# Layer norm sums on ScalarE and an earlier combination in a graph and experts kernel

## The edit

VectorE's bn_stats and bn_aggr of the second layer norm go. In their place ScalarE makes the sum of the row (Identity with an accumulated output), GpSimd makes the negated mean of it, ScalarE makes the sum of the squared differences, and GpSimd makes the reciprocal root as before. On TensorE the transposes move from behind the second similarity group to behind the first, the combination from behind the third to behind the second, and the transpose of w behind the combination. On ScalarE and GpSimd the steps are put in another order. The renaming of buffers and semaphores is cut.

```diff
@@ -117,8 +117,10 @@
         x_cur = sb("x_cur", [P, 2, D])
         lhs4 = sb("lhs4", [P, 4, P])
         r1 = sb("r1", [P, D])
-        st6b = sb("st6b", [P, 6])
-        mvb = sb("mvb", [P, 2])
+        junk = sb("junk", [P, D])
+        x1_sum = sb("x1_sum", [P, 1])
+        neg_mean = sb("neg_mean", [P, 1])
+        square_sum = sb("square_sum", [P, 1])
         veps = sb("veps", [P, 1])
         rstd = sb("rstd", [P, 1])
         shift = sb("shift", [P, 1])
...
@@ -407,15 +410,21 @@
                 pool.tensor_tensor(x1[:, bass.ds(t, 1), :].rearrange("p o d -> p (o d)"), r1[:], x_cur[:, b],
                                    ALU.add).then_inc(x1_ready, 1)
 
+            def mean_of(t):
+
+                at_least(pool, x2_ready, t)
+                wait_apart(pool, sum_ready, t + 1, apart_pool)
+                pool.tensor_scalar(neg_mean[:], x1_sum[:], -1.0 / D, None, ALU.mult).then_inc(mean_ready, 1)
+
             def rstd_of(t):
 
-                at_least(pool, x2_ready, t)
-                wait_apart(pool, mv_ready, t + 1, apart_pool)
-                pool.tensor_scalar(veps[:], mvb[:, 1:2], EPS, UP ** -2, ALU.add, ALU.mult).then_inc(veps_step, 1)
+                wait_apart(pool, squares_ready, t + 1, apart_pool)
+                pool.tensor_scalar(veps[:], square_sum[:], UP ** -2 / D, EPS * UP ** -2, ALU.mult,
+                                   ALU.add).then_inc(veps_step, 1)
                 wait_apart(pool, veps_step, 2 * t + 1, apart_pool)
                 pool.tensor_tensor(rstd[:], veps[:], neg_half[:, 0:1], ALU.pow).then_inc(veps_step, 1)
                 wait_apart(pool, veps_step, 2 * t + 2, apart_pool)
-                pool.tensor_scalar(shift[:], mvb[:, 0:1], rstd[:], -1.0, ALU.mult, ALU.mult).then_inc(rstd_ready, 1)
+                pool.tensor_tensor(shift[:], neg_mean[:], rstd[:], ALU.mult).then_inc(rstd_ready, 1)
 
             def low_of_x2t(t):
 
@@ -440,16 +449,17 @@
             def step(i, b, live):
                 if live(-1):
                     fall_top(i - 1)
-                if live(4):
-                    mask_part(i + 4, b)
                 if live(0):
                     pairs(i, b)
                 if live(2):
                     residual(i + 2, b)
+                    mean_of(i + 2)
                 if live(-1) and live(0):
                     weigh(i - 1)
                 if live(2):
                     rstd_of(i + 2)
+                if live(4):
+                    mask_part(i + 4, b)
                 if live(-1) and live(0):
                     normalise_weights(i - 1)
                     sum_heads(i - 1)
@@ -470,6 +480,7 @@
             rstd_of_x(3)
             low_of_x(2)
             residual(0, 0)
+            mean_of(0)
             rstd_of(0)
             low_of_x2t(0)
             pool.wait_ge(mask_rest, 3)
@@ -536,6 +547,17 @@
                 at_least(act, x1_ready, t)
                 act.activation(r1[:], ob_ps, ACT.Relu, scale=1.0 / UP).then_inc(r1_ready, 1)
 
+            def sum_of(t):
+
+                wait_apart(act, x1_ready, t + 1, apart_act)
+                act.activation(junk[:], x1[:, bass.ds(t, 1), :].rearrange("p o d -> p (o d)"), ACT.Identity,
+                               accum_out=x1_sum[:]).then_inc(sum_ready, 1)
+
+            def squares_of(t):
+                wait_apart(act, mean_ready, t + 1, apart_act)
+                act.activation(junk[:], x1[:, bass.ds(t, 1), :].rearrange("p o d -> p (o d)"), ACT.Square,
+                               bias=neg_mean[:], accum_out=square_sum[:]).then_inc(squares_ready, 1)
+
             def normalise(t):
 
                 at_least(act, tp2_done, t)
@@ -595,34 +617,40 @@
                     keep_sim(i + 1, 1 - b, 0)
                 if live(2) and not (type(i) is int and i == -1):
                     mean(i + 2, b)
+                if live(2):
+                    keep_lhs(i + 2)
                 if live(1):
                     keep_sim(i + 1, 1 - b, 1)
-                if live(2):
-                    keep_lhs(i + 2)
                 if live(-1):
                     exp_top(i - 1)
                     exp(i - 1)
+                if live(2):
+                    relu(i + 2)
                 if live(-2):
                     keep_wt(i - 2)
                 if live(1):
                     keep_sim(i + 1, 1 - b, 2)
+                if live(2):
+                    sum_of(i + 2)
+                if live(1):
+                    keep_sim(i + 1, 1 - b, 3)
+                if live(2):
+                    squares_of(i + 2)
                 if b and live(0):
                     gelu_two(i - 1)
-                if live(2):
-                    relu(i + 2)
                 if live(-1):
                     mark(i - 1)
+                if live(2):
+                    normalise(i + 2)
+                if live(1):
+                    keep_h(i + 1, 1 - b)
                 if live(4):
                     mask_inv(i + 4, b, 0)
-                    mask_inv(i + 4, b, 1)
-                if live(1):
-                    keep_sim(i + 1, 1 - b, 3)
-                if live(1):
-                    keep_h(i + 1, 1 - b)
                 if live(-2):
                     keep_up(i - 2)
+                if live(4):
+                    mask_inv(i + 4, b, 1)
                 if live(2):
-                    normalise(i + 2)
                     keep_x2t(i + 2)
                 if live(4):
                     mask_of(i + 4, b)
@@ -641,6 +669,8 @@
             keep_wsim(2)
             keep_wsim(3)
             relu(0)
+            sum_of(0)
+            squares_of(0)
             for n in range(4, PH // 2):
                 keep_wsim(n)
             normalise(0)
@@ -840,14 +870,6 @@
                 dve.wait_ge(gelu_ready, t + 1)
                 dve.tensor_tensor(w[:], coef[:], gelu_all[:, t], ALU.mult).then_inc(w_ready, 1)
 
-            def stats(t):
-                wait_apart(dve, x1_ready, t + 1, apart_dve)
-                dve.bn_stats(st6b[:], x1[:, bass.ds(t, 1), :].rearrange("p o d -> p (o d)")).then_inc(st_step, 1)
-
-            def mean_and_variance(t):
-                wait_apart(dve, st_step, t + 1, apart_dve)
-                dve.bn_aggr(mvb[:], st6b[:]).then_inc(mv_ready, 1)
-
             def step(i, b, live):
 
                 count[b] = 0
@@ -871,13 +893,8 @@
                     one_over_sum(i - 1)
                     if not live(0):
                         weigh_last()
-                if live(2) and live(0):
-                    take(i, b, b, 0, lambda: stats(i + 2), lambda: mean_and_variance(i + 2))
-                elif live(0):
+                if live(0):
                     take(i, b, b, 0)
-                elif live(2):
-                    stats(i + 2)
-                    mean_and_variance(i + 2)
                 if live(1):
                     rank(i + 1, 1 - b, b, 2)
                 if live(0):
@@ -893,8 +910,6 @@
                 largest(n)
             mask_whole(1, 1)
             largest(4)
-            stats(0)
-            mean_and_variance(0)
             for n in range(5, PH // 2):
                 largest(n)
             scale_wsim()
@@ -1013,16 +1028,16 @@
             def step(i, b, live):
                 if live(1):
                     similar(i + 1, (0,))
+                if live(2):
+                    turn(i + 2, b)
+                if live(1):
+                    similar(i + 1, (1,))
+                if live(2):
+                    combine(i + 2)
                 if live(-2):
                     turn_w(i - 2)
                 if live(1):
-                    similar(i + 1, (1,))
-                if live(2):
-                    turn(i + 2, b)
-                if live(1):
                     similar(i + 1, (2,))
-                if live(2):
-                    combine(i + 2)
                 if live(-2):
                     ascend(i - 2)
                 if live(1):
```

More of the change, by code:

```diff
@@ L191, in graph_and_experts @@
             sem("tp_done"), sem("lhs_ready"), sem("ob_done"), sem("r1_ready"), sem("x1_ready"))
-        st_step, mv_ready, veps_step, rstd_ready, x2_ready = (
-            sem("st_step"), sem("mv_ready"), sem("veps_step"), sem("rstd_ready"), sem("x2_ready"))
+        sum_ready, mean_ready, squares_ready, veps_step, rstd_ready, x2_ready = (
+            sem("sum_ready"), sem("mean_ready"), sem("squares_ready"), sem("veps_step"), sem("rstd_ready"),
+            sem("x2_ready"))
         x2hi_ready, x2lo_ready = sem("x2hi_ready"), sem("x2lo_ready")
```

## The program it belongs to

```python
def gnn(x, adj, ...):                       # called on layernorm(x)
    mask = (adj > 0).astype(x.dtype)
    agg = mask @ x / jnp.maximum(jnp.sum(mask, axis=1, keepdims=True), 1.0)
    combined = jnp.concatenate([x @ W_self + b_self, agg @ W_nb + b_nb], axis=-1)
    return jax.nn.relu(combined @ W_comb + b_comb)

def ffn(x, ...):                            # called on layernorm(x), 8 heads, 128 keys, top 16
    q = (x @ W_q).reshape(b, n, 2, 8, 128).transpose(2, 0, 1, 3, 4)
    sim = jnp.einsum('pbnhd,hkpd->pbnhk', q, keys)
    sx, ix = top_k(sim[0], 16); sy, iy = top_k(sim[1], 16)
    scores, pk_idx = top_k(all sums sx + sy, 16)
    h = gelu(jnp.einsum('bnd,bnhkd->bnhk', x, down_embed[pk_idx]))
    return jnp.einsum('bnhk,bnhkd->bnd', softmax(scores) * h, up_embed[pk_idx])

x = x + gnn(layernorm(x), adj)
x = x + ffn(layernorm(x))
```

## The kernel as it stood

| | before |
|---|---|
| time, median of 3 runs | 486.99 us (486.95 to 487.14) |
| profiled execution | 487.83 us, span 486.1 us |
| VectorE busy, whole span / 100 to 400 us | 93% / 99.6% |
| TensorE busy, whole span / 100 to 400 us | 87% / 97% |
| ScalarE busy, whole span / 100 to 400 us | 70% / 80% |
| GpSimd busy, whole span / 100 to 400 us | 58% / 64% |
| granted TensorE clock, 100 to 400 us | 1.00 |
| bn_stats, mean of one | 0.42 us |
| bn_aggr, mean of one | 0.17 us |
| ScalarE's normalising, mean of one | 0.60 us |
| table load on ScalarE, one for each step (exp in even, gelu in odd ones) | 1.28 us |

### Its profile

One profiled execution on the slowest core, in us unless ns is written; L12 is line 12 of the kernel. 1 busy time (PEld: TensorE's weight loads), 2 busy tenths in 40 slices (PEclk: granted clock), 3 DMA queues, 4 the chain that ended last, 5 costly groups with the idle time before them and its releaser, 6 DMA issues. The chain is left out here.

```text
span 486.1 us, 12034 instructions
## 1 busy us (share of the span) xinstructions
PE 422.0 (87%) x2640; PEld 281.3 (58%) x2640; DVE 452.2 (93%) x3171; ACT 342.7 (70%) x557; POOL 282.4 (58%) x592
## 2 busy tenths in 40 slices
PE   0669999899999999999999999999999999995612
PEld 0449667556665667566665676666656676562201
DVE  5846889999999999999999999999999999999983
ACT  1745676787788778877887778877887787744431
POOL 3831233567656665667566765676566756566452
PEclk9989999999999999999999999999999999998855
DMA  8967612443245423442254324541354231000001
GB/s 270 408 243 260 223 53 112 164 162 124 69 158 175 147 60 139 173 169 77 99 173 173 99 85 162 173 137 61 147 173 159 73 135 32 11 13 1 12 11 33
DMA packets 20297, 62.53 MB, mean 129 GB/s; under 512 B 2299, under 2 KB 16686, under 8 KB 16686
## 3 DMA queue, kind: packets, MB, share of 16 engines
q1 hardware_dynamic: 20270, 62.24, 37.0%
HBM read 55.42 MB, written 3.41 MB: 121 GB/s over the span
## 5 line engine op out<-in xcount | busy, mean ns | idle before, releaser
L952 PE MATMUL agg_ps<-hi,mask 128*128 128x257 f16 x676 | 153.6, 274 | 0.0
L951 PE MATMUL agg_ps<-lo,mask 128*128 128x256 f16 x650 | 146.3, 274 | 4.8 <-DVE lo L689 3.1
L554 ACT ACTIVATE sim_sb<-sim_ps,wsim_scale 128x512 f32<-128x512 f32 x104 | 71.2, 684 | 56.8 <-PE sim_ps L993 54.5
L768 DVE MATCH_REPLACE8 rest<-s,sim_sb 128x128 f32<-128x128 f32 x416 | 110.2, 278 | 0.0
L763 DVE MAX8 s<-sim_sb 128x8 f32<-128x128 f32 x416 | 89.7, 279 | 0.8 <-ACT sim_sb L554 0.7
L993 PE MATMUL sim_ps<-wsim_hi,x2t_hi 128*128 128x512 f16 x208 | 80.2, 385 | 11.3 <-POOL x2t_lo L424 10.0
L773 DVE MAX8 s<-rest 128x8 f32<-128x128 f32 x416 | 89.8, 280 | 0.0
L993 PE MATMUL sim_ps<-wsim_lo,x2t_hi 128*128 128x512 f16 x208 | 79.8, 384 | 0.0
L993 PE MATMUL sim_ps<-wsim_hi,x2t_lo 128*128 128x512 f16 x208 | 79.8, 384 | 0.0
L952 PEld LDWEIGHTS agg_ps<-hi,mask 128*128 128x128 f16 x676 | 68.0, 101 | 8.4 <-issue 0.4
L951 PEld LDWEIGHTS agg_ps<-lo,mask 128*128 128x128 f16 x650 | 63.8, 98 | 13.0 <-issue 5.7
(11 more groups left out here) (115 smaller groups left out, 766.7 us busy)
## 6 DMA issues: line engine op xcount, KB each, us to landing
raw<-in_adj_t SPq DMA_DIRECT2D x26, 1664.0 KB, 7.1
xs_cur<-xs SPq DMA_DIRECT2D x26, 128.0 KB, 6.8
x_cur<-in_x SPq DMA_DIRECT2D x25, 128.0 KB, 6.5
out_x<-out_sb SPq DMA_DIRECT2D x25, 128.0 KB, 5.8
xs<-in_x SPq DMA_DIRECT2D x3, 768.0 KB, 8.8
x<-in_wq_t SPq DMA_DIRECT2D x1, 2048.0 KB, 14.6
x<-in_keys_t SPq DMA_DIRECT2D x1, 1024.0 KB, 16.5
xs<-in_x SPq DMA_DIRECT2D x1, 896.0 KB, 7.1
```

The costliest lines, as they stand in the source:

```text
L554: act.activation(sim_sb[:, b, 4 * g:4 * g + 4], sim_ps[g % 2][:], ACT.Copy, scale=wsim_scale[:, 2:3]).then_inc(sim_ready, 1)
L768: done[k] = signal(dve.match_replace(rest[:, k], best[k][:, 0:8], sim_sb[:, b, q], TAKEN), sb_)
L951: pe.matmul(agg_ps[b][:, 0:D], mask[:, b, c], lo[:, c], start=False, stop=False)
L952: mm = pe.matmul(agg_ps[b][:, 0:D + 1], mask[:, b, c], hi[:, c, 0:D + 1], start=(c == 0), stop=(c == T - 1))
```

## Forecast, written ahead of the run

The prediction took the lengthened chain from one tile's first similarity product to the next's, not VectorE, to rule. 5.1 us more in 21 full steps (107 us) and some 10 in partial steps gave 487 + 117 = 604 us, range 565 to 635.

## Measured

The edit cost 24.5% of the run time.

The changed kernel takes 606.29 us (605.65 to 606.74, 4 runs) against 487.06 us beside it: 1.2446 times as long, 95% interval 1.2425 to 1.2468, or 119.2 us more.

A forecast was written before the change was run, and what follows sets the result against it.

The forecast's parts named there:

- second step: ScalarE and GpSimd: squares end near 11.7 us, then marks and weighing precede the root; shift 14.8 us (even), 16.4 (odd).
- VectorE's relief: VectorE: taking the statistics off saves about 0.4 us a tile, 10 us in all, but the longer chain then rules.
- The transposes a group sooner: TensorE: transposes wait for aggn, can't start sooner, so TensorE stands 1.4 us; groups three and four slip.
- third step: ScalarE: normalising is followed by both mask inversions (2.42 us) ahead of the x2t copies; next tile about 20.3 or 21.8 us.
- The step's length: Whole chain: the next tile starts at about 20.3 us (even) or 21.8 us (odd), 21 on average, against 15.94.
- first term: Steady stage: 5.1 us more in each of 21 full steps, 107 us, beside some 10 us for the partial steps.

## Review

### Why the prediction was right, and where one step of it was not

The forecast was 604 us and the kernel takes 606.3, with the kernel before at 487.1.

**The main cause.** Marking what was taken, which stood behind the relu on ScalarE, now stands behind the sum of squares and, in odd steps, the gelu with its table load. GpSimd weighs with the marks ahead of the layer norm's reciprocal root, and VectorE's selection waits for them. So work that the layer norm doesn't need lies between its squares and its root: 3.4 us in an odd step and 1.8 in an even one. With this one instruction put back behind the relu and nothing else changed, the kernel took 546.1 us: 60.2 of the 119.2 us. The prediction named it as its second step, and had the shift (the negated mean times the root, the last thing that the normalising needs) ready at 16.4 us (odd) and 14.8 us (even) from the step's start; the trace has 16.1 and 14.7.

ScalarE, VectorE and GpSimd take their lists in order: the Trainium skill's "PSUM — Partial Sum Buffer", section "Engine vs sequencer instructions", calls their queues strict FIFO. The trace agrees: GpSimd had the squares from 266.86 us on and did nothing with them until the weighing was over at 270.18.

**VectorE's relief.** The prediction put it at 0.4 us a tile, 10 us in all, and said that it would not be seen, as the chain would rule. VectorE's busy time fell by only 3.9 us in all (452.2 to 448.3), 0.15 a tile, and VectorE went from 99.6% busy in the steady stage to 75%. Moving the statistics alone, in the old lists, made the kernel slower, 513.4 us: with two passes and a mean between them the shift came 12.5 us into the step instead of 11.7, and the step took 16.91 us instead of 15.94. With the new lists and the statistics back on VectorE it took 615.8 us, so there the sums are not what costs.

**The transposes a group sooner.** The prediction said that they can't start sooner, since the mean comes behind the first similarity copy, and that TensorE stands 1.4 us. The trace has waits of 1.22 and 1.41 us, the transposes 2.7 us into the step against 2.9, and the combination at 4.8 against 4.9. The group that was to be hidden behind the wait is now behind the combination, and the third and fourth groups end later. How much of the total this part costs by itself stays open. TensorE's order put into the kernel before took 591.1 us, but mostly since ScalarE's list no longer matched it.

**The step that failed: the masks.** The prediction's third step let the mask inversions (2.4 us on ScalarE), which come ahead of the copies of x2t, set when the next tile starts. In the changed kernel the copies end at 275.49 us, but GpSimd's w, which stands ahead of x2t_lo, ends only at 275.76, and x2t_lo follows it. With the inversions moved behind the copies, the copies ended 2.2 us after the shift instead of 3.9 and w no sooner (4.2 us after it in both), and the kernel took 611.2 us, 4.9 more. So it was GpSimd's own list behind the shift (its share of the mask, the weights, w) that held x2t_lo; the forecast came out because ScalarE's list is about equally long. With the marks put back, the inversions behind the copies and GpSimd's share of the mask at the start of its step, x2t_lo came 3.4 us behind the shift instead of 4.2, and yet the kernel took 564.2 us against 546.1: TensorE's wait for the next mean grew from 1.3 to 2.0 us on average, and in even steps its granted clock fell behind it (0.91 on average over the step, and 19.7 us instead of 18.55). What the inversions and GpSimd's share do apart, with the marks back, was not measured.

**The step's length.** The prediction had 21.8 us (odd) and 20.3 (even); in the steps read, an odd one took 21.42 us and an even one 19.86. It charged 107 us to 21 full steps and 10 us to those that fill and empty the pipeline. The trace has 97.5 us more in its 20 full steps (414.4 against 316.9), which leaves 21.7 of the 119.2 us to the others. The first term was too large by 10 us and the second too small by 12, so that the total came within 2.3 us is in part luck.

Between the 546.1 us with the marks back and the 513.4 us of the old lists with the sums moved lie 32.7 us. They belong together to the order of TensorE's groups, to the rest of ScalarE's new order (its copies, relu, squares, gelu and inversions) and to the place of GpSimd's share of the mask; which has how much was not separated. The remaining 26.3 us are the price of the sums in the old lists; in the new lists they cost nothing (615.8 us without them).

### What to carry to other kernels

In a software pipeline with one ordered list for each engine, follow the closed chain from a step's first instruction to the next step's, and count on every engine all that stands ahead of each link, needed or not. An instruction moved on one engine moves whatever waits for it on the others: one mark of 0.6 us cost 60 us, since a GpSimd product that needs it stood ahead of the root. Taking 0.4 us from an engine at 99.6% pays only if no other chain of nearly the same length gets longer by it.

### What the runs showed of the hardware that was not expected

TensorE's granted clock fell only at the end of a stall, so that the work behind it ran slow. In the changed kernel TensorE stood for 3.41 us before the transposes of x2, until 272.51 us; the clock was 1.00 up to 272.0 us and 0.66 on average from there to 272.5. These are windows of that odd step and of the even one after it (us; busy time and count of TensorE's matmuls, its weight loads, VectorE, ScalarE and GpSimd; granted clock, DMA share, GB/s):

```profile
269.20:272.50 3.30, 0.00 (x0) 0.02 (x1) 3.30 (x31) 0.83 (x3) 2.80 (x6) 0.95 0.00 0
272.50:274.60 2.10, 2.09 (x10) 1.59 (x11) 2.10 (x17) 2.10 (x3) 1.74 (x3) 0.50 0.00 0
292.50:294.50 2.00, 1.99 (x18) 1.81 (x19) 2.00 (x17) 2.00 (x3) 1.64 (x4) 1.00 0.00 0
```

At 0.50, the 1.2 GHz level, TensorE got through 10 matmuls in 2.1 us, and at 1.00 through 18 in 2.0 us. The even step's stall of 1.84 us brought no fall. Such a fall came in every odd step of the steady stage; with the marks put back, where TensorE's waits are at most 1.4 us, the granted clock from 100 to 480 us was 1.00. In the step shown it cost little, since x2t_lo was late anyway: the next step could have started some 0.2 us sooner. It isn't always so. In the odd step from 337.9 us the clock stayed at 0.50 until the next step's start at 360.51, though x2t_lo had been ready since 358.80, and that step took 22.66 us.

A table load on ScalarE took 1.28 us and the gelu started 1.30 us after it began, while the engine had stopped only 0.02 us ahead of it. The Trainium skill's "ScalarE: Activation LUTs", section "What ACT_TABLE_LOAD costs", gives 1283 ns for the load, which agrees, and a drain of about 1380 ns on top, which no switch in these rows shows; an estimate from that page's figure is that ScalarE would have lost 1.4 us more in every step.
